# Relational layers with TensorE's step in two runs, and weight products two strips ahead

**Profiler page.** The page is one execution under the profiler, slowest core; times in us unless marked ns, Lnnn a source line. Parts: engine busy times, 40 slices in busy tenths (PEclk is TensorE's granted clock), DMA queues, the critical chain, the costliest instruction groups (busy, mean ns, idle before and its releaser), DMA issues. The chain is left out here.

```text
span 3363.0 us, 90775 instructions
## 1 busy us (share of the span) xinstructions
PE 2950.8 (88%) x27040; PEld 1847.2 (55%) x27068; DVE 2591.9 (77%) x7869; ACT 1801.0 (54%) x5112; POOL 2044.5 (61%) x2081
## 2 busy tenths in 40 slices
PE   4684849939999999996999999999799999899997
PEld 4573638825555555553555555555355555455554
DVE  4647979948888888884999999999655554799987
ACT  3250004415555555553777777777533333688887
POOL 0077730037777777774776666766377776666664
PEclk9996975659999999997999999999899999899999
DMA  0000020026666676763555554555366665677776
GB/s 16 1 3 2 2 86 22 3 63 177 187 189 187 185 185 186 185 187 102 150 147 146 147 145 144 145 147 147 97 175 176 175 177 162 181 213 210 213 204 165
DMA packets 342363, 456.79 MB, mean 136 GB/s; under 512 B 83868, under 2 KB 311893, under 8 KB 341717
## 3 DMA queue, kind: packets, MB, share of 16 engines
q1 hardware_dynamic: 276405, 333.18, 31.6%
q0 software_dynamic: 65824, 121.94, 17.3%
HBM read 317.78 MB, written 136.92 MB: 135 GB/s over the span
## 5 line engine op out<-in xcount | busy, mean ns | idle before, releaser
L2837 PE MATMUL r_ps_h<-r_sel,r_y 128*128 128x384 bf16 x2620 | 731.7, 329 | 27.3 <-DVE r_y L2618 25.4
L2727 ACT ACTIVATE r_y<-r_yt,n_rw 128x128 f32<-128x128 f32 (+1 forms) x1310 | 440.1, 392 | 442.0 <-DVE r_yt L2596 270.6
L2550 POOL DMA_INDIRECT r_xg<-dram_h,n_idx x524 | 506.3, 966 | 221.6 <-issue 218.9
L2550 POOL DMA_INDIRECT r_xg<-in_x,n_idx x524 | 518.6, 990 | 175.6 <-issue 164.4
L2837 PEld LDWEIGHTS r_ps_h<-r_sel,r_y 128*128 128x128 bf16 x2620 | 256.2, 98 | 360.0 <-DVE r_y L2618 171.3
L2837 PE MATMUL r_ps_h<-r_sel,r_yr 128*128 128x384 bf16 x1310 | 428.3, 327 | 0.0
L3007 POOL DMA_INDIRECT k_xg<-dram_hs,n_gi x328 | 313.4, 956 | 180.6 <-issue 88.6
L2610 DVE TENSOR_SCALAR r_sel<-n_iota,n_rw 128x384 bf16<-128x384 f16 x1310 | 407.2, 360 | 0.2 <-issue 0.2
L3007 POOL DMA_INDIRECT k_xg<-dram_x,n_gi x328 | 320.2, 976 | 140.7 <-issue 94.8
L1555 POOL DMA_INDIRECT dram_slots<-b_recs,b_rowi x196 | 214.9, 1096 | 225.4 <-DVEq L1679 163.3
L2616 DVE TENSOR_TENSOR r_yr<-r_y 128x384 f32<-128x384 f32 (+1 forms) x524 | 252.2, 481 | 48.1 <-ACT r_y L2727 25.7
(11 more groups left out here) (382 smaller groups left out, 6427.6 us busy)
## 6 DMA issues: line engine op xcount, KB each, us to landing
r_xin<-in_xt SPq DMA_DIRECT2D x131, 192.0 KB, 2.5
r_cb<-dram_crow SPq DMA_DIRECT2D x131, 192.0 KB
dram_h1t<-r_hc SPq DMA_DIRECT2D x131, 192.0 KB
dram_h<-r_outb SPq DMA_DIRECT2D x131, 192.0 KB
r_xin<-dram_h1t SPq DMA_DIRECT2D x131, 192.0 KB, 2.4
dram_x<-r_outb SPq DMA_DIRECT2D x131, 192.0 KB
k_xin<-dram_x SPq DMA_DIRECT2D x131, 192.0 KB, 2.9
dram_hs<-k_outb SPq DMA_DIRECT2D x131, 192.0 KB
```

The source lines that it names most:

```text
L2550: G.indirect_dma_start(to_, None, gathered[0:sh.N, :], bass.IndirectOffsetOnAxis(ap=at, axis=0)) \
L2727: ins = C.activation(y[0:n, q, c, :], yt[0:n, q % 2, c, :], ACT.Copy, scale=at_of(rw, j)[0:n, TILES + c:TILES + c + 1])
L2837: ins = M.matmul(acc, piece, sel[:, h, c, :], start=False, stop=c == last_tile and k == 2)
```

**Starting point.**

| what | before |
|---|---|
| median time | 3382.39 us |
| the profiled execution's own time | 3366.22 us |
| span of the profile | 3363.0 us |
| TensorE matmul busy | 2950.8 us (88%) |
| VectorE busy | 2591.9 us (77%) |
| ScalarE busy | 1801.0 us (54%) |
| GpSimd busy | 2044.5 us (61%) |
| mean granted TensorE clock | 0.937 of full speed |

**Computes.**

```python
def _L0_gnn_ref(edge_index, edge_type, embeddings, rgcn_weights, rgcn_biases):
    ...
    for l in range(N_LAYERS):
        W, b = (rgcn_weights[l], rgcn_biases[l])
        agg = jax.ops.segment_sum(output[srcs], seg, num_segments=2 * R * n)
        agg = agg.reshape(2 * R, n, -1)
        hidden = output @ W[-1] + b[-1]
        for r in range(R):
            for inv in (0, 1):
                s = r + R * inv
                msum = agg[s] @ W[s] + count[s] * b[s]
                hidden = 2.0 * (hidden + msum) / cnt[s]
        if l + 1 < N_LAYERS:
            hidden = jax.nn.relu(hidden)
        output = hidden
    return output
...
x = _layernorm(x + _L0_gnn_ref(edge_index, edge_type_9, x, L0_gnn_rgcn_weights, L0_gnn_rgcn_biases), axis=-1)
x = _layernorm(x + _L1_gnn_ref(x, edge_index, L1_gnn_W1, L1_gnn_b1, L1_gnn_W2, L1_gnn_b2), axis=-1)
```

**Patch.** The order of calls in the steps of VectorE, ScalarE and TensorE is changed in both relational layers. TensorE's step becomes: the bias product and all fifteen scatter products (bf16), then the node's own weight product, both parts of the weight products of strip j+2, the turn back of strip j, and the turns of strip j+3 (fp32). Before, the parts alternated, and the weight products were made in the step of their scatter or the step ahead. VectorE adds biases for strip j+2 and prepares selections and pieces for strip j+1 in one go; ScalarE copies a finished strip first and then scales strip j+2 and copies strip j+3. The operations themselves, their sizes and the buffers stay.

```diff
@@ VectorE
+                def made(j, q):
+                    v.wait_ge(ya_ps, j + 2)
+                    with_bias(0, yt[:, q % 2, :, :]).then_inc(ya_raw, 1)
+                    v.wait_ge(yb_ps, j + 2)
+                    with_bias(1, yt[:, q % 2, :, :]).then_inc(yb_raw, 1)
+
+                def ready(j, q, quad):
+                    selections(j, q, FIRST)
+                    v.wait_ge(ysp_in[q], quad * 16 + 16)
+                    pieces(j, q, slice(0, 3), ya_up, ya_rest, ya_sb)
+                    selections(j, q, SECOND)
+                    pieces(j, q, slice(3, 5), yb_up, yb_rest, yb_sb)
...
                 def step(j, q, quad):
...
-                    v.wait_ge(ysp_in[q], quad * 16 + 16)
-                    pieces(j, q, slice(0, 3), ya_up, ya_rest, ya_sb)
-                    v.wait_ge(yb_ps, j + 2)
-                    with_bias(1, yt[:, q % 2, :, :]).then_inc(yb_raw, 1)
+                    if whole or j >= 1:
+                        v.wait_ge(closed, j)
+                    if whole or j + 1 < NS:
+                        ready(j + 1, nxt, quad1)
+                    if not last and (whole or j >= 1):
+                        hidden_scaled(j - 1, prv, quad0)
                     if last and (whole or j >= 2):
                         norm(j - 2, (q - 2) % QUAD)
-                    if whole or j >= 1:
-                        v.wait_ge(closed, j)
-                    if more:
-                        selections(j + 1, nxt, FIRST)
-                    if not last and (whole or j >= 1):
-                        hidden_scaled(j - 1, prv, quad0)
-                    pieces(j, q, slice(3, 5), yb_up, yb_rest, yb_sb)
                     if last and (whole or j >= 1):
                         out(j - 1, prv, quad0)
-                    if more:
-                        v.wait_ge(ya_ps, j + 3)
-                        with_bias(0, yt[:, nxt % 2, :, :]).then_inc(ya_raw, 1)
+                    if whole or j + 2 < NS:
+                        made(j + 2, (q + 2) % QUAD)
                     if last and (whole or j >= 1):
                         variance(j - 1, prv)
-                    if more:
-                        selections(j + 1, nxt, SECOND)
-                        if not last:
-                            own_scaled(j + 1, nxt, quad1)
+                    if not last and (whole or j + 1 < NS):
+                        own_scaled(j + 1, nxt, quad1)
@@ ScalarE
                 def step(j, q, quad):
                     whole = not isinstance(j, int)
-                    more = whole or j + 1 < NS
-                    weighted(j, q, FIRST, ya_raw, ya_up)
                     if last and (whole or j >= 2):
                         deviation(j - 2, (q - 2) % QUAD)
-                    if whole or j >= 1:
-                        hidden(j - 1, (q - 1) % QUAD)
-                    if more:
-                        copy_a(j + 1, 2 * P if q % 2 == 0 else 3 * P)
-                    weighted(j, q, SECOND, yb_raw, yb_up)
+                    hidden(j, q)
                     if last and (whole or j >= 2):
                         normalize(j - 2, (q - 2) % QUAD, quad if q >= 2 else quad - 1)
-                    if not last and (whole or j >= 1):
-                        rows_out(j - 1, (q - 1) % QUAD, quad if q else quad - 1)
-                    if more:
-                        copy_b(j + 1)
+                    if whole or j + 2 < NS:
+                        weighted(j + 2, (q + 2) % QUAD, FIRST, ya_raw, ya_up)
+                        weighted(j + 2, (q + 2) % QUAD, SECOND, yb_raw, yb_up)
+                    if whole or j + 3 < NS:
+                        copy_a(j + 3, 2 * P if q % 2 == 0 else 3 * P)
+                        copy_b(j + 3)
+                    if not last:
+                        rows_out(j, q, quad)
@@ TensorE
+                def turned(j, q, quad):
+                    got = 48 if q % 2 == 0 else 32
+                    pe.wait_ge(land_a[q], quad * got + got)
+                    turn_a(q, xg[:, q, :, :], P)
+                    pe.wait_ge(land_b[q], quad * 32 + 32)
+                    turn_b(xg[:, q, :, :])
...
                     M.matmul(acc, b9, c9[:, q, :], start=True, stop=False)
-                    if more:
-                        got = 48 if nxt % 2 == 0 else 32
-                        pe.wait_ge(land_a[nxt], quad1 * got + got)
-                        turn_a(nxt, xg[:, nxt, :, :], P)
-                    if whole or j >= 1:
-                        pe.wait_ge(yb_raw, j)
-                    product_b(j)
+                    pe.wait_ge(ya_sb, j + 1)
+                    scatter(acc, q, FIRST)
+                    pe.wait_ge(yb_sb, j + 1)
+                    scatter(acc, q, SECOND)
                     if last:
                         pe.wait_ge(own_in[q], quad * 16 + 16)
-                        M.matmul(acc, wself, xin[:, q, :], start=False, stop=False)
+                        M.matmul(acc, wself, xin[:, q, :], start=False, stop=True).then_inc(closed, 1)
                     else:
                         pe.wait_ge(xt_sb, j + 1)
-                        M.matmul(acc, wself, xt[:, q % 2, :], start=False, stop=False)
-                    pe.wait_ge(ya_sb, j + 1)
-                    scatter(acc, q, FIRST, -1)
-                    if whole or j >= 1:
-                        unturn(j - 1)
-                    if more:
-                        pe.wait_ge(land_b[nxt], quad1 * 32 + 32)
-                        turn_b(xg[:, nxt, :, :])
-                        pe.wait_ge(ya_raw, j + 1)
-                        product_a(j + 1, nxt)
-                    pe.wait_ge(yb_sb, j + 1)
-                    scatter(acc, q, SECOND, TILES - 1).then_inc(closed, 1)
+                        M.matmul(acc, wself, xt[:, q % 2, :], start=False, stop=True).then_inc(closed, 1)
+                    if whole or j + 2 < NS:
+                        pe.wait_ge(ya_raw, j + 2)
+                        product_a(j + 2, (q + 2) % QUAD)
+                        pe.wait_ge(yb_raw, j + 2)
+                        product_b(j + 2)
+                    unturn(j)
+                    if whole or j + 3 < NS:
+                        turned(j + 3, (q + 3) % QUAD, quad if q == 0 else quad + 1)
```

More of the change, by code:

```diff
@@ L2657, in norm @@
                         .then_inc(shift_sb, 1)
[L2659 to L2662, removed]
+                def made(j, q):
[9 more added lines that the diff above has]
+                    pieces(j, q, slice(3, 5), yb_up, yb_rest, yb_sb)
+                made(0, 0)
+                made(1, 1)
+                ready(0, 0, 0)
                 if not last:
@@ L2764, in _ @@
                 copy_b(0)
+                weighted(0, 0, FIRST, ya_raw, ya_up)
+                weighted(0, 0, SECOND, yb_raw, yb_up)
+                copy_a(1, 2 * P)
+                copy_b(1)
+                weighted(1, 1, FIRST, ya_raw, ya_up)
+                weighted(1, 1, SECOND, yb_raw, yb_up)
+                copy_a(2, 3 * P)
+                copy_b(2)
                 def step(j, q, quad):
                     whole = not isinstance(j, int)
-                    more = whole or j + 1 < NS
-                    weighted(j, q, FIRST, ya_raw, ya_up)
                     if last and (whole or j >= 2):
                         deviation(j - 2, (q - 2) % QUAD)
-                    if whole or j >= 1:
-                        hidden(j - 1, (q - 1) % QUAD)
-                    if more:
-                        copy_a(j + 1, 2 * P if q % 2 == 0 else 3 * P)
-                    weighted(j, q, SECOND, yb_raw, yb_up)
+                    hidden(j, q)
                     if last and (whole or j >= 2):
                         normalize(j - 2, (q - 2) % QUAD, quad if q >= 2 else quad - 1)
-                    if not last and (whole or j >= 1):
-                        rows_out(j - 1, (q - 1) % QUAD, quad if q else quad - 1)
-                    if more:
-                        copy_b(j + 1)
+                    if whole or j + 2 < NS:
[6 more added lines that the diff above has]
+                        rows_out(j, q, quad)
                 each_strip_of(act, sh, step)
-                k = NS - 1
                 if last:
[L2787 to L2794, removed]
+                    for k in (NS - 2, NS - 1):
+                        deviation(k, k % QUAD)
+                        normalize(k, k % QUAD, k // QUAD)
             @block.tensor
@@ L2831, in product_b, with scatter @@
                     ins.then_inc(yb_ps, 1)
-                def scatter(acc, q, tiles, last_tile):
+                def scatter(acc, q, tiles):
                     h = q % 2
@@ L2836, in scatter @@
                         for k, piece in enumerate((upper(y[:, q, :, :])[:, c, :], upper(yr[:, h, :, :])[:, c, :], y2[:, h, c, :])):
-                            ins = M.matmul(acc, piece, sel[:, h, c, :], start=False, stop=c == last_tile and k == 2)
-                    return ins
```

(48 more changed lines are left out.)

**Estimate beforehand.** The prediction took TensorE to bound the first layer, and VectorE's idle time as well as TensorE to hold the second: 3382 - 26 - 31 + 8 = 3333 us, range 3285 to 3378.

**Outcome.** Change in run time: -1.7%.

The changed kernel takes 3323.18 us (3316.97 to 3330.97 in four runs) against 3381.96 us, a ratio of 0.9827 with a 95% interval of 0.9811 to 0.9843: 59 us, or 1.7%, faster. The profiled execution took 3316.97 us, its span is 3313.5 us.

The account below looks back on a forecast made before the run.

Parts of the forecast that it names:

- its first term: First relational layer: TensorE sets the pace, so its new order saves 131 x 0.2 = 26 us.
- its second: Second relational layer: two strips of lead take most of VectorE's wait for weight products, 0.24 us a strip, 31 us.
- TensorE's step, forecast 0.2 us less: First layer: bias product straight ahead of the scatter products saves 0.2 us of a step of about 6.05 us.
- VectorE's work of 5.85 us a strip: Second layer: VectorE's work of about 5.85 us a strip is the floor below the gain from the lead.
- The start, forecast 4 us in each layer: Start of each relational layer: filling the deeper pipeline costs an estimated 4 us, 8 us in the sum.
- The way to a slower kernel: TensorE's closing transpose back makes engines take turns: 0.4 us more a second-layer strip, 3434 us; slower by over 0.2%: 0.17.

**Why the total was right and its terms were wrong.**

Nearly all of the measured gain of 59 us came in the second layer, whose strips went from 6.35 to 5.89 us apart. Its main cause is that the hand-over waits between VectorE and TensorE fell away there (23.3 and 29.1 us in 700 before, 0.0 after) and that TensorE's step became shorter (0.41 us in the first layer, from 6.04 to 5.63 us, seen where GpSimd does not hold it). GpSimd's gathers then set a new limit of about 5.9 us a strip in both layers, and about half of what the change could give was lost to it. GpSimd relieved means here that one of its 4.5 gathers a strip is replaced by 128 consecutive rows from another queue (which are not the rows the edges name): with that the same change is worth 114 us (ratio 0.966) instead of 59 (0.9827), and the kernel before gains nothing from it (1.0020).

That the forecast of 3333 us came within 10 us of the measured 3323 is luck: its first term was 26 us too large and its second 22 us too small.

- **First layer, forecast 26 us: nothing.** The step that failed was to look only at TensorE, because it was 100 of 100 us busy, and to take what it waits for as ready. GpSimd stood at 77 of 100, but every gather is followed by 0.30 us that counts as idle, so 77 is nearly full. GpSimd's gathers with the idle time between them come to 5.96 us a strip before and after: GpSimd lost its 16 us of waits, and its gathers grew from 990 to 1019 ns, 15 us over 524. TensorE's shorter step became waiting for rows; the layer's last strip starts at 1535.62 us against 1535.69. With GpSimd relieved the strips are 5.63 us apart.
- **TensorE's step, forecast 0.2 us less because the lone bias product stands next to other bf16 products: 0.41 us less, for another reason.** The bias product still loses 0.1 us on either side after the change. What costs is a change of the array's shape as the profile names it (128*128, 9*128, 128*32), not of the type. A strip had six such changes before (into and out of 9*128 once, into and out of 128*32 twice); it has four now, since both parts of the weight products stand together. With GpSimd relieved, separating them again costs 0.32 us a strip; an fp32 product of 128*128 in the middle of the bf16 run costs nothing (5.63 us either way); padding the bias product to 128 rows takes 0.21 us off. The remaining 0.09 of the 0.41 us was not traced to one place. The Trainium skill's page "TensorEngine Tiling (Array Packing)" says under "Key Properties" that a change of the tiling mode, not of the tile alone, drains TensorE. The trace fits it: 0.25 to 0.27 us from start to start across a change of shape where 0.16 us is usual. Whether these shapes are the page's modes, and whether the engine drains, no run here shows.
- **Second layer, forecast 31 us from making the weight products two strips ahead (the lead): 53 us.** That the lead would take VectorE's wait was right: it idled 29.1 us in 700 ahead of its bias add before, and 0.0 after, and TensorE's wait of 23.3 us for VectorE's split is 0.0 as well. The term was too small because it left out TensorE's shorter step: with the lead kept and the weight products separated again the layer takes 6.08 us a strip, against 6.35 before and 5.89 with the whole change. So about 0.27 us a strip come with the lead, near the 0.24 that the forecast gave it, and 0.19 with the unbroken run. The lead by itself, apart from the new place of the bias product and the other moves in the three engines' order, was not tried.
- **VectorE's work of 5.85 us a strip, which the forecast took as the floor of the second layer: not one.** VectorE's busy time fell to 0.929 x 5.89 = 5.47 us a strip with the same instructions, and with GpSimd relieved the layer ran at 5.78 us.
- **The start, forecast 4 us in each layer for filling the deeper pipeline: 6.6 us.** From the first turn to the first scatter product 19.4 us became 26.0 us in both layers, as two strips' products and three strips' turns are now made ahead. In the second layer the strips' smaller distance gains 60 us over 129 distances, and the second strip starts 7 us later: that leaves the 53. In the first layer the 8 us that the strips gain (6.04 to 5.98 us) go the same way, and the layer ends where GpSimd's gathers end.
- **The way to a slower kernel**, TensorE waiting for VectorE's residual sum at its turn back, was priced at 0.4 us a strip. The wait is there, 0.17 us a strip in the second layer, and below GpSimd's limit it cost nothing that can be seen.

**What to carry to other kernels.**

Before a gain on the busiest engine is counted, take the next engine's time per step with its fixed gaps included: here GpSimd's 77% was nearly a full queue. On TensorE, put products of one array shape together, and pad a lone short product to the common shape; a change between bf16 and fp32 at the same shape cost nothing here. If two terms of a forecast are wrong in opposite ways the total still fits, so compare the stages and not only the time.

**What was not expected of the hardware.**

The lengths of gathers and of VectorE's selections changed though only the order of the work did. A gather takes 0.94 us at its shortest; the mean of four of a strip's 4.5 went from 990 to 1019 ns in the first layer and from 966 to 1009 ns in the second, while that of the tile shared by two strips fell from 1060 to 949 ns in the second (1600 to 2250 us). VectorE's selections (fp16 to bf16, 128x384) went the other way, from 382 to 324 ns in the second layer (1600 to 2250 us), 0.29 us less a strip for its five; in the first they went from 345 to 349 ns (800 to 1450 us). The Trainium skill's page "SBUF — State Buffer" says under "SBUF: two separate sides" that VectorE in a two-port mode locks GpSimd out of the port pair they share, so that GpSimd cannot write a transfer's descriptors. A trade of the one's waiting for the other's would fit the second layer, where gathers grew and selections shrank, but not the first, where both grew; no run here isolates it.

That a bias product over 128 rows, 119 of them zeros, costs less than one over 9 rows (0.16 us against 0.27 from start to start, and 0.21 us a strip in all) was not expected in that size either.
